# Two attention layers and an MLP on one core: second-layer key projections in other slots, dense bursts of two parts instead of three, wider steps around the layer norms

## The chip, the cores and the metric

The kernel runs on one core of one Trainium2 chip. The metric is the time of one execution on the device in microseconds (us). The engines by the names that the profile uses: PE is TensorE (matmuls), with PEld for its weight loads; DVE is VectorE, ACT is ScalarE, POOL is GpSimd, SP is the queue that issues most of the DMAs.

## The reference

Four batches, 256 queries (width 256), 512 context rows. All is float32 at the interface.

```python
# layer 0: 32 query heads of width 8, 8 key/value heads
q = x @ Wq + bq ; k = ctx @ Wk + bk ; v = ctx @ Wv + bv
out = softmax(q k^T / sqrt(8) + mask) v        # 4 query heads share a key head
x = out @ Wo + bo + x
x = (x - mean(x)) * rsqrt(var(x) + 1e-6) * gamma + beta
# layer 1: 16 heads of width 16
y = layer_norm(x) * ln1_w + ln1_b
q = y @ q_w + q_b ; k = ctx @ k_w + k_b ; v = ctx @ v_w + v_b
h = softmax(where(keymask, q k^T / sqrt(16), lowest)) v @ cproj_w + cproj_b + x
y = layer_norm(h) * ln2_w + ln2_b
return h + gelu_tanh(y @ fc_w + fc_b) @ proj_w + proj_b
```

Keys and values of both layers depend on the context alone, so those of layer 1 can be made at any time; queries of layer 1 need the output of layer 0.

## The kernel before

**Units and slots.** The attention of both layers is cut into 24 units of 8 heads: 16 for layer 0 (4 per batch), then 8 for layer 1 (2 per batch). A unit has 4 steps of 4 slots, so 16 slots; a batch of layer 0 has 64 slots (`BATCH_SLOTS`), layer 0 ends with slot 255 and the attention with slot 383 for its scores. In slot k TensorE does one score matmul (into one of 3 buffers `sc`, L1088), from which VectorE takes the row maxima (L830), and, 32 slots behind (`LAG` = 8 steps), one matmul of the transposed scores shifted by the maxima (into one of 2 buffers `st`, L1108 in layer 0, L1114 in layer 1), from which ScalarE takes the exponentials (L960). In the slot with k % 4 == 1 TensorE multiplies four exponential tiles with the values (L1140, L1143; "PV" below). Slots 0 to 31 thus have scores only: this is the fill. Slots 384 to 417 have no scores.

**The maxima's way.** When a unit's 16 maxima are there, POOL splits them into three bf16 parts (`split_maxima`, L740 to L743, at slot k % 16 == 0), TensorE turns them (the piece "m", L1214, in slot 16n + 19), ScalarE copies them (L1005) and SP writes them by DMA into the rows of the query stack that the shifted matmul of 12 slots later reads.

**Dense work.** Projections, output projections and the MLP are "pieces" between the slots' matmuls: k0, q0, k1_0, k1_1, q1, c0, w0, w1 have 4 parts each (a part of 256 columns, float32), a v has 2, f0 to f3 have 4, p0 and p1 have 8; a (turning the attention's output), y (turning the normed rows), m and o have one. All use one of two PSUM banks `misc`. The function `schedule()` places them: each has a slot from which it is ready (`ready`, from what it depends on plus a distance in slots) and a due slot (`due`); in slots before L1_SLOT + LB = 288 only slots with k % 4 == 3 have credit, and up to `BURST` parts less the small pieces go there; later up to 4 parts go into any slot but the PV one. The four engines and SP walk the slots in the same order, each with its own waits.

**After a projection** (k0, q0, k1, q1) ScalarE copies it twice (L990, L994), POOL splits it into bf16 parts (`split`, L508 to L510), SP writes six DMAs to DRAM (`write`, L526) and later reads the stacked form (`read0`, `read1`).

**Around the layer norms.** w0 in slot t: VectorE adds `xr` (input plus a constant row, made by POOL in `add_bias`, L754, in slot 56 of each batch's 64) and takes moments (L892, L859, L862); POOL makes the inverse deviation (`inv_std`, L748, L749); VectorE centres (L869) in slot t + LN_AT[0]; POOL applies gamma and beta and prepares the residual in three additions (L786, L787, L789); VectorE takes moments again in t + LN_AT[1] and centres in t + LN_AT[2]; then y1 and q1 follow. `load_x(b + 1)` is issued by SP in the slot after w0 of batch b, since `xs` is a single buffer. Layer 1 has one norm after w1, then y2, f, a GELU made of steps on ScalarE and VectorE (`GELU_AT`), and p.

**Fixed order.** On POOL a slot's work goes in this order: `split_maxima`, `clamp` of the mask, `inv_std`, the three additions, the second `inv_std`, `split`, `add_bias`. At the start the pieces of slot -1 run before the attention: k0, q0, v0 to v3 and k1_0 of batch 0 and the flag that says whether the mask is zero (it waits for a 2 MB load and a reduction over it). The weights of layer-1 keys (`wk1`) are loaded by SP right behind the mask.

The slots named in the prediction are those that `schedule()` gives, worked through with the constants before and after. Before, the results are taken, one slot after the last part, in these slots: k1_0 of batches 1 to 3 in 32, 96, 172 and k1_1 of batches 0 to 3 in 44, 60, 112, 188; w0 of batches 0 to 3 in 120, 180, 244, 299; the last piece in 441. After: k1_0 of batches 0 to 3 in 6, 92, 204, 244, k1_1 in 40, 108, 228, 260; w0 in 124, 184, 252, 299; the last piece in 444.

Of the kernel before, what the change touches and what calls it, by code (L numbers as in the profile page):

```python
# [87 lines left out]
PV_AT = 1  # L88
BURST_AT, BURST = 3, 3
WARM = 18  # L90
# [4 lines left out]

LN_AT = (2, 7, 10)
GELU_AT = (2, 3)
MAX_AT = 3
WRITE_AT = 6

# [7 lines left out]
def schedule():  # L108
# [8 lines left out]
    large.append(("c0", 0))  # L117
    first = [(n, 0) for n in ("k0", "q0", "v0", "v1", "v2", "v3", "k1_0", "flag")]
    for op in first:
# [5 lines left out]
    def ready(n, b):  # L125

        last = {0: (b + 1) * NU[0] - 1, 1: L1_FIRST + (b + 1) * NU[1] - 1}
        after = {"k0": lambda: [(("k1_1", b - 2), 10)] if b > 1 else [],
                 "q0": lambda: [(("k0", b), 0), (("q0", b - 1), 12)], "v": lambda: [(("k0", b), 0)], "k1": lambda: [(("k0", b), 0)],
                 "a0": lambda: [(("o", last[0]), 2)] + ([(("q1", b - 1), 0)] if b else []), "w0": lambda: [(("a0", b), 1)],  # L130
                 "y1": lambda: [(("w0", b), LN_AT[2] + (5 if b < B - 1 else 1))], "q1": lambda: [(("y1", b), 1)],
                 "a1": lambda: [(("o", last[1]), 2), (("f3", b - 1) if b else ("q1", B - 1), 0)], "w1": lambda: [(("a1", b), 1)],
                 "y2": lambda: [(("w1", b), LN_AT[0] + 3)], "f": lambda: [(("y2", b), 1)] + ([(("p1", b - 1), 0)] if b else []) + [((f"f{i}", b), 0) for i in range(int(n[1]))],
                 "p": lambda: [(("f3", b), 1 if b == B - 1 else GELU_AT[1] + 1)] + [((f"p{i}", b), 0) for i in range(int(n[1]))], "c0": lambda: []}
        key = n if n in after else n[:2] if n[:2] in after else n[0]
        w = BATCH_SLOTS * (b - 1)
        at = {"k0": w + 2, "q0": w + 10, "v": w + 16, "k1": w + 26 + 16 * (n == "k1_1") if b else 4, "c0": 40}.get(key, 0)
        for op, d in after[key]():
            if op not in used:
                return None  # L140
            at = max(at, used[op] + d)
        return at

    def due(n, b):

        key = n if n in ("k0", "q0", "c0") else n[:2] if n[:2] == "k1" else n[0]
        w = BATCH_SLOTS * (b - 1)
        return {"k0": w + 4, "q0": w + 16, "v": w + BATCH_SLOTS + 16, "c0": 80,
                "k1": w + 36 + 16 * (n == "k1_1") if b else 40}.get(key, (ready(n, b) or 0) + (2 if n[0] in "awy" else 16))

# [20 lines left out]
    while small or large or now:  # L171
# [6 lines left out]
        over = k > LAST_PV  # L178
        if k < L1_SLOT + LB:
            credit = BURST - 1 * len(row) if k % BANKS == BURST_AT else 0  # L180
        else:
            credit = 1 if over else 0 if k % BANKS == PV_AT else 4
# [69 lines left out]
def build(nc, xT, x, ctxT, mask, keymask, keymaskT, Wq0, Wk0, Wv, Wo0, Wq1, Wk1, Wc1, fcw, pjw, cols, rows, eye, out):  # L252
    with ExitStack() as ctx:
# [194 lines left out]
        def freed(ins, n, b):  # L448
            return ins.then_inc(s_me[PLACE[n, b][0]], 1)
# [99 lines left out]
        def _(sp):  # L549
# [93 lines left out]
            sp.dma_start(mk, mask.rearrange("b (t p) k -> p (b t) k", p=P)).then_inc(s_mask, 16)  # L643
            load(2, wk1, Wk1.rearrange("(c p) n -> p c n", p=P))
            for i in range(FIRST):
# [4 lines left out]
            read0(0, 0, 1, s_stu)  # L650
            read0(0, 1, UG, s_st0[0])
            load_ctx(1)
            full(sp, "q0", 0)
# [46 lines left out]
        def _(pool):  # L700
# [68 lines left out]
            for k in range(END):  # L769
# [23 lines left out]
                for i, (at, _, _) in enumerate(SPLITS):  # L793
                    if at >= 0 and split_at(i) == k:
                        split(pool, chain, i)
                b, at = k // (BATCH_STEPS * BANKS), k % (BATCH_STEPS * BANKS)
                if b < B and at == (BATCH_STEPS - 2) * BANKS:
                    add_bias(b)

        @block.vector  # L800
        def _(dve):
# [76 lines left out]
            for t in range(-1, END):  # L878
                if 0 <= t < ALL * BANKS:
                    maxima(t)  # L880
                for n, b in ops_at(t):
# [20 lines left out]
                    if n[0] == "p":  # L902
                        m = full(dve, n, b)
                        q = int(n[1])
                        dve.wait_ge(s_h1r, b + 1)
                        await_(dve, s_out, 16 * QT * b)
                        freed(dve.tensor_tensor(y[:, q, :], m[:, 0:D], res[:, b, q, :], ALU.add), n, b)  # L907
                for n, b in ops_at(t, FC):
                    if b < B - 1:
                        i = int(n[1])  # L910
                        x, w = gelu_pair(i), u[:, i % 2, :]
                        await_(dve, s_g, gelus(n, b) - 2)
                        emptied(dve, b, n)
                        chain.link(dve, dve.tensor_tensor(w, x, x, ALU.mult))
                        dve.scalar_tensor_tensor(w, w, 1.0 / (4.0 * GELU_CUBE), x, ALU.add, ALU.mult).then_inc(s_gu, 1)
                for n, b in ops_at(t - GELU_AT[1], FC):
                    if b < B - 1:
                        i = int(n[1])
                        x, w = gelu_pair(i), u[:, i % 2, :]
                        dve.wait_ge(s_gt, gelus(n, b))  # L920
                        dve.scalar_tensor_tensor(x, w, 1.0, x, ALU.add, ALU.mult).then_inc(s_g, 1)  # L921
                for n, b in ops_at(t - LN_AT[0], ("w0", "w1")):
# [401 lines left out]
```

## Time and profile before

| | us |
|---|---|
| median of 3 runs | 524.0 |
| lowest, highest | 521.5, 524.79 |
| the profiled execution's own time | 526.65 |
| its span, first to last instruction | 524.9 |
| PE busy | 454.6 |
| DVE busy | 324.8 |
| ACT busy | 300.5 |
| POOL busy | 130.0 |
| mean granted TensorE clock | 0.928 |

The profiled execution took 1.75 us more than its span, and 2.65 us more than the median. Busy times are those of engines that run side by side; PE's contain modelled ends of pipelined matmuls. The stages used below begin where VectorE begins the maxima of slots 0, 32, 64, 112, 176, 240 and 320, at 27.09, 60.98, 91.54, 137.98, 207.47, 269.11 and 352.70 us; the reductions of slots 368 and 383 begin at 422.03 and 443.94 us.

### The profile page before, as it was taken

Reading aid. Unit: us, or ns where it says so; the run is one execution under the profiler, and the core shown is the slowest. Engines: PE = TensorE matmul, PEld = TensorE weight load, DVE = VectorE, ACT = ScalarE, POOL = GpSimd, SP = SyncE. Lnnn points to the kernel's source line nnn. Section 1 sums busy time; section 2 is a strip of 40 time slices with the busy share of each in tenths; the row PEclk is TensorE's granted clock in tenths of the full one; section 3 lists DMA queues with packets and bytes.
Section 4 is the critical chain, followed back from the end, with each engine's and each line's share of the span. In section 5 each row is a group of like instructions: output and inputs, shape, how many; then the busy total and the mean of one; then the engine's idle time right before and its main releaser. Section 6 shows DMA issues by size and latency. Waiting matters only on the chain.

```text
span 524.9 us, 7475 instructions
## 1 busy us (share of the span) xinstructions
PE 454.6 (87%) x2675; PEld 208.1 (40%) x2675; DVE 324.8 (62%) x594; ACT 300.5 (57%) x591; POOL 130.0 (25%) x217
## 2 busy tenths in 40 slices
PE   5759899999978999879998999789879997989857
PEld 4423332333312333222232324345547554646645
DVE  4447658766676667856888676756792778126120
ACT  3201367777754777647777666576672666469131
POOL 4144432255241553342015110401200110010010
PEclk9955889999977999978999999899997999999979
DMA  7780663317220075611500028304302000000000
GB/s 234 219 277 0 148 155 85 110 48 148 69 81 3 6 158 139 176 59 38 148 12 18 2 62 235 117 14 143 96 11 94 12 3 0 23 1 0 21 0 21
DMA packets 35292, 41.80 MB, mean 80 GB/s; under 512 B 4017, under 2 KB 30357, under 8 KB 34165
## 3 DMA queue, kind: packets, MB, share of 16 engines
q1 hardware_dynamic: 33052, 39.95, 27.5%
q10 hardware_dynamic: 2200, 1.33, 0.9%
q8 instruction: 24, 0.39, 0.3%
q14 instruction: 16, 0.12, 0.1%
HBM read 25.38 MB, written 15.60 MB: 78 GB/s over the span
## 4 chain that ended last, share of the span: by engine, by line
PE 63%; ACT 11%; DVE 8%; DMA 6%; issue 5%; POOL 4%; SPq 2%; ACTq 0%; POOLq 0%; DVEq 0%
PE sc L1088 11%; PE outp L1140 8%; PE misc L1253 6%; PE st L1108 6%; PE misc L1245 6%; PE misc L1171 5%; ACT pt L960 4%; PE outp L1143 4%; PE st L1114 3%; PE misc L1164 3%; PE misc L1193 3%; DVE mx L830 3%; DMA xs<-in_x 3%; PE misc L1158 3%; PE misc L1218 2%
## 5 line engine op out<-in xcount | busy, mean ns | idle before, releaser
L830 DVE TENSOR_REDUCE mx<-sc 128x1 f32<-128x512 f32 x384 | 246.4, 684 | 116.9 <-PE sc L1088 114.7
L960 ACT ACTIVATE pt<-st 128x512 f32<-128x512 f32 x256 | 145.7, 602 | 83.8 <-PE st L1108 82.8
L1088 PE MATMUL sc<-stack 48*128 48x512 bf16 (+1 forms) x320 | 111.3, 413 | 14.3 <-DVE mx L830 12.2
L960 ACT ACTIVATE pt<-st,kmcol 128x512 f32<-128x512 f32 x128 | 85.0, 689 | 64.0 <-PE st L1114 63.8
L1108 PE MATMUL st<-stack 51*128 51x512 bf16 x256 | 90.3, 399 | 11.8 <-ACT pt L960 9.5
L1140 PE MATMUL outp<-pt,vs 128*9 128x512 f32 x512 | 71.0, 628 | 0.0
L1088 PEld LDWEIGHTS sc<-stack 48*128 48x128 bf16 (+1 forms) x320 | 22.7, 96 | 95.9 <-DVE mx L830 70.3
L740 POOL CAST mparts<-mx 128x16 bf16<-128x16 f32 x24 | 4.7, 196 | 209.3 <-DVE mx L830 209.3
L1171 PE MATMUL misc<-cxT,wk 128*128 128x256 f32 x96 | 31.2, 458 | 10.1 <-DMA wk<-in_Wk 5.3
L1253 PE MATMUL misc<-wmlp,g 128*128 128x256 f32 x128 | 34.1, 420 | 4.8 <-DVE g L921 3.8
L1108 PEld LDWEIGHTS st<-stack 51*128 51x128 bf16 x256 | 19.6, 94 | 40.5 <-ACT pt L960 30.6
L1143 PE MATMUL outp<-pt,vs 128*17 128x256 f32 x512 | 35.0, 387 | 0.0
L1245 PE MATMUL misc<-fT,wmlp 128*128 128x256 f32 x128 | 31.7, 397 | 2.1 <-ACT fT L1011 2.1
L748 POOL TENSOR_SCALAR ve<-mv 128x2 f32<-128x2 f32 x12 | 2.6, 220 | 113.5 <-DVE mv L862 113.3
L1253 PEld LDWEIGHTS misc<-wmlp,g 128*128 128x128 f32 x128 | 26.1, 212 | 10.0 <-issue 6.1
L1114 PE MATMUL st<-stack 99*128 99x256 bf16 x128 | 23.5, 273 | 4.2 <-ACT pt L960 3.7
L1245 PEld LDWEIGHTS misc<-fT,wmlp 128*128 128x128 f32 x128 | 24.4, 199 | 6.5 <-issue 3.2
L1171 PEld LDWEIGHTS misc<-cxT,wk 128*128 128x128 f32 x96 | 19.3, 220 | 19.3 <-issue 10.1
L508 POOL TENSOR_TENSOR pf<-pf,parts 128x512 f32<-128x512 f32 (+1 forms) x18 | 20.8, 1156 | 24.4 <-ACT pf L994 17.5
L907 DVE TENSOR_TENSOR y<-misc,res 128x256 f32<-128x256 f32 x8 | 3.4, 422 | 37.7 <-PE misc L1253 37.7
L1114 PE MATMUL st<-qs,ks 99*128 99x256 bf16 x128 | 25.1, 278 | 1.8 <-ACT pt L960 1.1
L1088 PE MATMUL sc<-ks,qs 100*128 100x512 bf16 x64 | 24.7, 386 | 1.2 <-DVE mx L830 0.9
(93 smaller groups left out, 492.6 us busy)
## 6 DMA issues: line engine op xcount, KB each, us to landing
kd<-parts SPq DMA_DIRECT2D x48, 128.0 KB
qd<-parts SPq DMA_DIRECT2D x45, 128.0 KB
ks<-kd SPq DMA_DIRECT2D x4, 800.0 KB
stack<-kd SPq DMA_DIRECT2D x4, 800.0 KB
stack<-qd SPq DMA_DIRECT2D x6, 384.0 KB, 6.7
cxT<-in_ctxT SPq DMA_DIRECT2D x4, 512.0 KB, 4.6
wmlp<-in_mask SPq DMA_DIRECT2D x1, 2048.0 KB, 9.1
qs<-qd SPq DMA_DIRECT2D x4, 400.0 KB
```

Of the source, the lines that this page charges most:

```text
L508: chain.link(eng, eng.tensor_tensor(a, a, p3[:, 0], ALU.subtract))
L830: dve.tensor_reduce(mx[:, n % 2, c:c + 1], sc[k % SR][:], AX.X, ALU.max, negate=True).then_inc(s_sr, 1)
L960: act.activation(pt[:, s % 3, j, :], stb[k % TR][:], ACT.Exp, bias=bias).then_inc(s_ex, 1)
L1088: ins = pe.matmul(sc[k % SR][:], left, right, start=True, stop=not more)
L1108: ins = pe.matmul(bank[:], keys0(b)[r, u, kt * P:(kt + 1) * P], queries0(b)[r, h:h + 2, :], start=True, stop=not more)
L1114: ins = pe.matmul(bank[:, i * LQ:(i + 1) * LQ], keys1(n)[r, h, kt * P:(kt + 1) * P], queries1(n)[r, h, :], start=True, stop=True)
L1140: ins = pe.matmul(to, vs[0][:, b, kt, gs, :], pt[:, s % 3, j, :], start=kt == 0, stop=kt == KT - 1)
L1143: ins = pe.matmul(to[:, i * LQ:(i + 1) * LQ], vs[1][:, b, kt, u * UH + 2 * j + i, :], pt[:, s % 3, j, i * LQ:(i + 1) * LQ], start=kt == 0 ...
L1158: return pe.matmul(m[:, t * D:(t + 1) * D], fT[:, c, t * P:(t + 1) * P], w[:, c, :], start=c == 0, stop=c == C - 1)
L1171: return pe.matmul(m[:, h], w(c), cxT[:, b % 2, c, h], start=c == 0, stop=c == C - 1)
L1245: ins = pe.matmul(m[:, k * LQ:(k + 1) * LQ], wfc[:, c, o * P:(o + 1) * P], fT[:, c, :], start=c == 0, stop=c == C - 1)
L1253: ins = pe.matmul(m[:, 0:D], g[:, a, t * P:(t + 1) * P], wpj[:, a, :], start=a == 0, stop=a == FT - 1)
```

## The change

`BURST` goes from 3 to 2, and small pieces no longer take credit from it; in the fill (k < LB = 32) each slot may take one part, in any slot. k1_0 of batch 0 leaves the start and goes into slots 2 to 5, and the load of `wk1` moves behind the first stack reads on SP. The other second-layer keys get ready and due slots from `K1_AT`: those of batch 1 lie in slots 87 to 107, of batch 2 in 199 to 227, of batch 3 in 235 to 259. `LN_AT` goes from (2, 7, 10) to (3, 10, 14). `add_bias` of batch b moves from slot 56 of that batch to slot 8 of the next (slots 72, 136, 200, 264). An f waits three slots behind the f before the last one, p one slot more behind f3, and VectorE does the last GELU step of an earlier f before the first step of a new one.

```diff
--- before.py
+++ after.py
@@ -86,16 +86,19 @@
 BATCH_SLOTS = BATCH_STEPS * BANKS
 L1_SLOT = L1_FIRST * UNIT_SLOTS
 PV_AT = 1
-BURST_AT, BURST = 3, 3
+BURST_AT, BURST = 3, 2
 WARM = 18
 SPACING = 6
 EV_AT = 2
 EVACUATE = [(STEPS * n + STEPS - 1 + LAG + 1) * BANKS + EV_AT for n in range(len(UNITS))]
 LAST_PV = EVACUATE[-1]
 
-LN_AT = (2, 7, 10)
+LN_AT = (3, 10, 14)
 GELU_AT = (2, 3)
+
+K1_AT = (2, BATCH_SLOTS + 20, 3 * BATCH_SLOTS + 4, 3 * BATCH_SLOTS + 36)
 MAX_AT = 3
+XR_AT = 8
 WRITE_AT = 6
 
 PARTS = {"k0": 4, "q0": 4, "v": 2, "k1": 4, "q1": 4, "c0": 4, "a": 1, "y": 1, "w": 4, "f": 4, "p": 8, "m": 1, "o": 1, "flag": 1}
@@ -115,7 +118,7 @@
     for b in range(B):
         large += [(n, b) for n in ("a0", "w0", "y1", "q1", "a1", "w1", "y2", "f0", "f1", "f2", "f3", "p0", "p1")]
     large.append(("c0", 0))
-    first = [(n, 0) for n in ("k0", "q0", "v0", "v1", "v2", "v3", "k1_0", "flag")]
+    first = [(n, 0) for n in ("k0", "q0", "v0", "v1", "v2", "v3", "flag")]
     for op in first:
         order.append(op)
         pieces.setdefault(-1, []).extend((*op, a) for a in range(parts_of(op[0])))
@@ -130,11 +133,12 @@
                  "a0": lambda: [(("o", last[0]), 2)] + ([(("q1", b - 1), 0)] if b else []), "w0": lambda: [(("a0", b), 1)],
                  "y1": lambda: [(("w0", b), LN_AT[2] + (5 if b < B - 1 else 1))], "q1": lambda: [(("y1", b), 1)],
                  "a1": lambda: [(("o", last[1]), 2), (("f3", b - 1) if b else ("q1", B - 1), 0)], "w1": lambda: [(("a1", b), 1)],
-                 "y2": lambda: [(("w1", b), LN_AT[0] + 3)], "f": lambda: [(("y2", b), 1)] + ([(("p1", b - 1), 0)] if b else []) + [((f"f{i}", b), 0) for i in range(int(n[1]))],
-                 "p": lambda: [(("f3", b), 1 if b == B - 1 else GELU_AT[1] + 1)] + [((f"p{i}", b), 0) for i in range(int(n[1]))], "c0": lambda: []}
+                 "y2": lambda: [(("w1", b), LN_AT[0] + 3)], "f": lambda: [(("y2", b), 1)] + ([(("p1", b - 1), 0)] if b else []) + [((f"f{i}", b), GELU_AT[1] if i + 2 == int(n[1]) else 0) for i in range(int(n[1]))],
+                 "p": lambda: [(("f3", b), 1 if b == B - 1 else GELU_AT[1] + 2)] + [((f"p{i}", b), 0) for i in range(int(n[1]))], "c0": lambda: []}
         key = n if n in after else n[:2] if n[:2] in after else n[0]
         w = BATCH_SLOTS * (b - 1)
-        at = {"k0": w + 2, "q0": w + 10, "v": w + 16, "k1": w + 26 + 16 * (n == "k1_1") if b else 4, "c0": 40}.get(key, 0)
+        second = 16 * (n == "k1_1")
+        at = {"k0": w + (8 if b == 1 else -6), "q0": w + 10, "v": w + 16, "k1": K1_AT[b] + second, "c0": 40}.get(key, 0)
         for op, d in after[key]():
             if op not in used:
                 return None
@@ -146,7 +150,7 @@
         key = n if n in ("k0", "q0", "c0") else n[:2] if n[:2] == "k1" else n[0]
         w = BATCH_SLOTS * (b - 1)
         return {"k0": w + 4, "q0": w + 16, "v": w + BATCH_SLOTS + 16, "c0": 80,
-                "k1": w + 36 + 16 * (n == "k1_1") if b else 40}.get(key, (ready(n, b) or 0) + (2 if n[0] in "awy" else 16))
+                "k1": K1_AT[b] + 12 + 16 * (n == "k1_1")}.get(key, (ready(n, b) or 0) + (2 if n[0] in "awy" else 16))
 
     bank_of, bank_free, last_bank, now = {}, [0, 0], (len(first) - 1) % 2, None
     for i, op in enumerate(first):
@@ -176,8 +180,10 @@
             row.append((n, b, 0))
             finish((n, b), k)
         over = k > LAST_PV
-        if k < L1_SLOT + LB:
-            credit = BURST - 1 * len(row) if k % BANKS == BURST_AT else 0
+        if k < LB:
+            credit = 1 - len(row)
+        elif k < L1_SLOT + LB:
+            credit = BURST if k % BANKS == BURST_AT else 0
         else:
             credit = 1 if over else 0 if k % BANKS == PV_AT else 4
         while credit > 0:
@@ -641,7 +647,6 @@
             sp.wait_ge(s_w[6], 16 * W_COUNT[6])
             sp.wait_ge(s_w[0], 16 * W_COUNT[0])
             sp.dma_start(mk, mask.rearrange("b (t p) k -> p (b t) k", p=P)).then_inc(s_mask, 16)
-            load(2, wk1, Wk1.rearrange("(c p) n -> p c n", p=P))
             for i in range(FIRST):
                 sp.wait_ge(s_hi, i + 1)
                 write_pairs(sp, i, HIGH[i])
@@ -649,6 +654,7 @@
             write_pairs(sp, 0, LOW[0])
             read0(0, 0, 1, s_stu)
             read0(0, 1, UG, s_st0[0])
+            load(2, wk1, Wk1.rearrange("(c p) n -> p c n", p=P))
             load_ctx(1)
             full(sp, "q0", 0)
             load_xT(1)
@@ -793,8 +799,8 @@
                 for i, (at, _, _) in enumerate(SPLITS):
                     if at >= 0 and split_at(i) == k:
                         split(pool, chain, i)
-                b, at = k // (BATCH_STEPS * BANKS), k % (BATCH_STEPS * BANKS)
-                if b < B and at == (BATCH_STEPS - 2) * BANKS:
+                b = k // BATCH_SLOTS - 1
+                if 0 <= b < B and k % BATCH_SLOTS == XR_AT:
                     add_bias(b)
 
         @block.vector
@@ -905,6 +911,12 @@
                         dve.wait_ge(s_h1r, b + 1)
                         await_(dve, s_out, 16 * QT * b)
                         freed(dve.tensor_tensor(y[:, q, :], m[:, 0:D], res[:, b, q, :], ALU.add), n, b)
+                for n, b in ops_at(t - GELU_AT[1], FC):
+                    if b < B - 1:
+                        i = int(n[1])
+                        x, w = gelu_pair(i), u[:, i % 2, :]
+                        dve.wait_ge(s_gt, gelus(n, b))
+                        dve.scalar_tensor_tensor(x, w, 1.0, x, ALU.add, ALU.mult).then_inc(s_g, 1)
                 for n, b in ops_at(t, FC):
                     if b < B - 1:
                         i = int(n[1])
@@ -913,12 +925,6 @@
                         emptied(dve, b, n)
                         chain.link(dve, dve.tensor_tensor(w, x, x, ALU.mult))
                         dve.scalar_tensor_tensor(w, w, 1.0 / (4.0 * GELU_CUBE), x, ALU.add, ALU.mult).then_inc(s_gu, 1)
-                for n, b in ops_at(t - GELU_AT[1], FC):
-                    if b < B - 1:
-                        i = int(n[1])
-                        x, w = gelu_pair(i), u[:, i % 2, :]
-                        dve.wait_ge(s_gt, gelus(n, b))
-                        dve.scalar_tensor_tensor(x, w, 1.0, x, ALU.add, ALU.mult).then_inc(s_g, 1)
                 for n, b in ops_at(t - LN_AT[0], ("w0", "w1")):
                     if n == "w0":
                         if b > 0:
```

## Rows read from the trace of the kernel before

**Rows 1.** The page, part 1: TensorE's busy time, share and instructions.
```profile
PE 454.6 (87%) x2675; PEld 208.1 (40%) x2675; DVE 324.8 (62%) x594; ACT 300.5 (57%) x591; POOL 130.0 (25%) x217
```

**Rows 2.** Windows by stage: busy time and instructions of each engine, PEclk, DMA share, GB/s.
```profile
27.09:60.98 33.89, 26.98 (x70) 10.90 (x69) 19.79 (x32) 3.96 (x12) 12.14 (x19) 0.60 0.47 141
60.98:91.54 30.56, 28.04 (x156) 9.42 (x154) 21.62 (x38) 21.75 (x45) 11.81 (x14) 0.94 0.52 123
91.54:137.98 46.44, 44.49 (x264) 15.73 (x262) 32.33 (x57) 33.76 (x73) 18.46 (x29) 1.00 0.43 106
137.98:207.47 69.49, 60.55 (x342) 20.15 (x340) 46.65 (x89) 45.86 (x96) 26.43 (x38) 0.90 0.27 66
207.47:269.11 61.64, 54.40 (x314) 16.19 (x312) 45.69 (x89) 41.09 (x84) 17.76 (x33) 0.92 0.35 100
269.11:352.70 83.59, 75.87 (x472) 29.43 (x471) 61.17 (x122) 55.52 (x103) 18.84 (x35) 0.98 0.24 69
352.70:444.50 91.80, 82.17 (x596) 48.60 (x595) 65.25 (x117) 56.45 (x103) 10.52 (x25) 0.96 0.17 53
```

**Rows 3.** Timeline and DMA issues of the start and fill (start us, us, what, idle before).
```profile
25.49 0.43 SPq L551 DMA_DIRECT2D cxT<-in_ctxT  x1
...
32.26 2.90 PE L1171 MATMUL misc<-cxT,wk 128*128 128x256 f32 x6 [3.81 <-DMA cxT<-in_ctxT]
...
42.48 2.93 PE L1164 MATMUL misc<-xTs,wq 128*128 128x256 f32 x6
...
wk<-in_Wk SPq DMA_DIRECT2D x1, 256.0 KB, 9.3
```

**Rows 4.** Timeline, PE: PV sets of layer 0 that begin groups, one burst of parts.
```profile
102.89 1.04 PE L1140 MATMUL outp<-pt,vs 128*9 128x512 f32 x8
...
106.43 1.04 PE L1140 MATMUL outp<-pt,vs 128*9 128x512 f32 x8
...
207.52 1.05 PE L1140 MATMUL outp<-pt,vs 128*9 128x512 f32 x8
...
210.90 1.05 PE L1140 MATMUL outp<-pt,vs 128*9 128x512 f32 x8
...
213.00 1.56 PE L1171 MATMUL misc<-cxT,wk 128*128 128x256 f32 x6
...
252.85 1.04 PE L1140 MATMUL outp<-pt,vs 128*9 128x512 f32 x8
...
255.75 1.05 PE L1140 MATMUL outp<-pt,vs 128*9 128x512 f32 x8
```

**Rows 5.** Timeline, PE and POOL: waits behind the residual input and the layer norms.
```profile
149.98 1.70 PE L1140 MATMUL outp<-pt,vs 128*9 128x512 f32 x8
...
153.97 1.89 PE L1140 MATMUL outp<-pt,vs 128*9 128x512 f32 x8
...
160.00 0.27 PE L1214 MATMUL misc<-identb,mparts 128*48 128x128 bf16 x1 [1.40 <-POOL mparts L743]
...
163.18 1.37 PE L1140 MATMUL outp<-pt,vs 128*9 128x512 f32 x8
...
152.46 1.27 POOL L754 TENSOR_TENSOR xs<-xs,c 128x512 f32<-128x512 f32 x1 [2.91 <-DMA xs<-in_x]
...
223.00 0.39 PE L1108 MATMUL st<-stack 51*128 51x512 bf16 x2 [1.38 <-DMA stack<-mrows]
...
227.40 0.61 PE L1088 MATMUL sc<-stack 48*128 48x512 bf16 x1 [2.82 <-DVE mx L830]
```

**Rows 6.** Timeline, slots 301 to 307: POOL's three additions, then the maxima.
```profile
331.33 1.27 POOL L786 TENSOR_TENSOR h<-z,row 128x512 f32<-128x512 f32 x1 [0.92 <-DVE z L869]
...
336.43 0.22 PE L1214 MATMUL misc<-identb,mparts 128*48 128x128 bf16 x1 [1.92 <-POOL mparts L743]
```

**Rows 7.** Timeline, PE, layer 1: waits for the normed rows and the GELU.
```profile
370.54 0.63 PE L1152 MATMUL misc<-ident,z 128*128 128x128 f32 x4 [1.05 <-DVE z L869]
...
393.66 3.75 PE L1253 MATMUL misc<-wmlp,g 128*128 128x256 f32 x8 [1.88 <-DVE g L921]
```

## The prediction

> **What bounds the kernel now.** I read the page's busy shares first: TensorE is busy 87% of the span [rows 1]. Then a table of windows by stage, with edges at the slots where the change cuts [rows 2]. TensorE is the busiest engine in every stage, at 80% (fill) to 96% (slots 64 to 111), while VectorE has 19.8 of 33.9 us in the fill and 32.3 of 46.4 us in slots 64 to 111. Two things are to be seen there. Where dense parts are many, TensorE's work is the time. And the last columns but two give the granted clock: 0.60 in the fill, 0.90 and 0.92 in slots 112 to 239, that is stretches at half clock (1.2 instead of 2.4 GHz). At a mean clock c a stretch of length L has (1 - c)/0.5 of L at half clock: 27 us in the fill, 3.7 us in slots 32 to 63, 13.9, 9.9 and 7.3 us in the stages with 0.90, 0.92 and 0.96. The timeline then shows where TensorE stands and for whom [rows 5 to 7].
>
> **Prices.** A group is the four slots from one PV set to the next. With no part it takes 255.75 - 252.85 = 2.90 us, with a burst of three parts 106.43 - 102.89 = 3.54, with an m piece and one part 210.90 - 207.52 = 3.38 [rows 4]. A part costs TensorE 1.56/3 = 0.52 us at full clock [rows 4] and 2.93/3 = 0.98 at half [rows 3]. A group with two parts is not in the trace: it lies between 2.90 and 3.54, and by TensorE's work at 3.54 - 0.52 = 3.02; I take 3.1. So a four-part job costs 3.54 + 2.90 = 6.44 us as 3 + 1 and 6.2 as 2 + 2, a gain of 0.24. The larger effect is where parts go. Counted from the planner's slots (projection and value parts, before to after): start 20 to 16, fill 17 to 21, slots 32 to 63 15 to 11, 64 to 111 25 to 19, 112 to 175 28 to 26, 176 to 239 14 to 18, 240 to 319 13 to 21.
>
> **Start: 0.** The four parts of k1_0 leave a place that ends with the mask flag anyway. Their cover is the wait for that reduction. TensorE now idles there and the 18 warming matmuls may run at half clock, but slot 2 has a later wait.
>
> **Fill: -3.5.** The first dense part used to wait for the next context: issued at 25.49, used at 32.26 after 3.81 us of idling [rows 3]. Now the first part is k1_0 in slot 2, and its 256 KB of weights are issued in that same place on SP, behind the stack reads; the context's load is 0.5 us later but wanted only in slot 11. Half the bytes in the same place: I take arrival at 31.0. Bounds: at once (no wait, 3.5 us less) and 25.49 + 9.3 = 34.8, the landing that this load has today behind the mask [rows 3]. From there 21 parts come in single slots. A slot with a part is worth an estimated 1.4 us at half clock (0.98 and a score matmul) and 0.75 at full, an empty one VectorE's 0.62 (19.79/32 [rows 2]). All at half clock: 21 x 1.4 + 2 for the wider value parts + 9 x 0.62 = 37, slot 32 at 68. Full clock after the first eight parts: 13 x 0.75 + 8 x 1.4 + 5.6 + 0.8 = 27, slot 32 at 58. Before, TensorE had gaps after every burst, and 27 us of the fill stayed at half clock. One part a slot leaves no gap in slots 11 to 14 and 16 to 20, so I take 57.5 against 60.98. The page "TensorE: Matmul & The Clock Gate" of the Trainium skill (Part 1, the clock gate) says that sustained matmul activity raises the clock and idling lowers it. By it the first stretch, slots 2 to 5, would already raise it and slot 32 would come at 55.8; this trace agrees only in part, since its fill, busy as it is, has a mean clock of 0.60 [rows 2].
>
> **Slots 32 to 63: -3.5.** Four parts less, three of them the wider values: -2.3. The 3.7 us at half clock came from the crowd at the end of the fill: without it -1.2.
>
> **Slots 64 to 111: -3.8.** Six parts less at 0.52: -3.1; three jobs as 2 + 2: -0.7.
>
> **Slots 112 to 175: -5.2.** Here the residual input bites. POOL stands 2.91 us for `xs` at its `add_bias` of slot 120 (load issued only after w0), with the three norm additions and the maxima of slot 128 queued behind; TensorE then waits 1.40 us at the m piece, at half clock, and that one group takes 163.18 - 153.97 = 9.21 us, the one before it 3.99 [rows 5]. In slot 136 the load has had eleven slots. The groups go to 4.4 (3.38 + 1.0 for the norm on VectorE) and 3.1: -4.8, -0.9. Two parts less and four jobs as 2 + 2: -0.8, -1.0. New: z moves to slot 127, right ahead of `split_maxima` of slot 128, on POOL's queue. From the first addition to the m piece it is 336.43 - 331.33 = 5.1 us [rows 6]; TensorE gets there an estimated 2.5 slots after z (2.8 us), so it waits 2.3 (bounds: 0, and 4.3 if it is three slots ahead): +2.3.
>
> **Slots 176 to 239: -3.5.** POOL's input wait ends TensorE's 2.82 us for the maxima [rows 5]: -2.8. Of the 9.9 us at half clock most follow it: -2.9. Four parts more, all of them into groups with slack: +0.7. The 1.38 us for the maxima's rows [rows 5] is a DMA behind the two stack reads in slots 174 to 176, which stay, and TensorE comes sooner: +1.5.
>
> **Slots 240 to 319: +5.9.** Eight parts more: +4.2 if nothing hides them, 0 if empty groups hide all; from slot 256 the scores are those of layer 1, with less slack: +2.6. w0 of batch 2 moves to 252, its z to 255, again just ahead of a `split_maxima`: the wait of 2.3 appears at the m of slot 259, where none was. For batch 3 z goes from 301 to 302 and the 1.92 us in slot 307 [rows 6] become 2.9: +1.0.
>
> **From slot 320: -5.4.** y2 waits 1.05 us for z and p0 1.88 us for the last GELU step [rows 7]. z moves one slot and y2 two, so the gap grows by a slot (0.8 us): -2.4 for three batches. p0 gets a slot more, in two batches: -1.4. Of 7.3 us at half clock some four follow p0's wait: -2.1. At the end p1 of batch 2 stands as one lump of eight behind the last PV set: +0.5. The tail of batch 3 keeps its order.
>
> **Half clock anew: +4.0.** The new waits (slots 131, 259, 307) and the one for the rows can each pull the clock down, as at 153.97. I charge 1.0 each, a fifth of that group's excess of 4.8.
>
> **Sum.** -3.5 - 3.5 - 3.8 - 5.2 - 3.5 + 5.9 - 5.4 + 4.0 = -15.0 us: 511.65 against the profiled execution's 526.65 (span 524.9 and 1.75 around it), which is 2.65 above the median. On the median of 524.0 it is 509.0.
>
> **Rivals.** (a) *ScalarE or VectorE is the floor, not TensorE's parts.* A job costs ScalarE two copies and groups could be no shorter for having fewer parts. Then -2.3, -3.8, -1.8 of the sum go: 517. For it: the empty group's 2.90 us is well above TensorE's own work. Against: TensorE's 96% in slots 64 to 111 [rows 2]. (b) *The clock rises in the first dense stretch and stays.* Fill 1.7 better and no charge for half clock: 509.0 - 1.7 - 4.0 = 503.3. This is the page's rule at work; against it stands the 0.60. (c) *The weights come late*, at 34.8: +3.8, 512.8. (d) *Slower: TensorE stays at half clock.* Place: the whole fill and the three m pieces behind POOL's additions. Slot 32 at 68 instead of 57.5: +10.5. Each m wait drags its group as at 153.97, 4.8 instead of 1.0: +11.4. Together 509.0 + 21.9 = 530.9. It decides from 15 us, that is the fill at half clock and at least two of the three. For it: the fill is at 0.60 now, with more parts to come. Against: all these stretches are dense, and the old ones had gaps.
>
> **Chances.** My forecast 0.48, (a) 0.18, (b) 0.14, (c) 0.08, (d) 0.12. The measurement tells about 1% (5.2 us) from no change. Faster by more: most of my case and (c), all of (b), half of (a), 0.73. Slower by more: (d) less a bit, 0.11. Within: the rest, 0.16. The range goes from 498 (b, with no new m waits either) to 523 (my case with the fill at half clock and the m waits at their upper bound).
>
> **What would show it.** Right: slot 32's maxima begin at 56 to 59 us and the clock rises in slots 11 to 20; groups with two parts near 3.1 us; POOL has no wait for `xs`; slots 112 to 175 take 64 us; new waits of some 2 us stand at the m pieces of slots 131 and 259, from the maxima's parts; slots 240 to 319 are longer than 83.6; p0's wait is near 1. Wrong: a fill beyond 62 us, groups of two parts at 3.4 or more, a DMA named ahead of k1_0 after 33 us, or m waits over 4 us with half clock behind.

## The result and the profile after

The changed kernel takes 537.27 us (median of 4 runs, 530.31 to 549.31) against 524.39 for the kernel before: a ratio of 1.0204, with a 95% interval of 1.0127 to 1.0281. The profiled execution took 540.38 us, its span is 538.5. The ratios here and below leave out executions more than 1.5% longer than the shortest of the same kernel, here 540.38 and 549.31 us, with mean clocks of 0.892 and 0.872 against 0.916 and 0.907, so they can differ from what the medians give. The forecast was 509.0 with a range to 523.

The page of the changed kernel, part 1 and the granted clock of part 2 (40 slices):

```profile
PE 474.9 (88%) x2675; PEld 210.2 (39%) x2675; DVE 324.7 (60%) x594; ACT 301.5 (56%) x591; POOL 130.9 (24%) x217
...
PEclk9865599899998999998995559979998999999859
```

TensorE is busy 20 us longer than in [rows 1], with the same 2675 matmuls; VectorE and ScalarE have what they had. Two stretches of fives and sixes among the clock's 40 digits say where to look: slices 3 to 5 and 22 to 24.

The windows by stage, edges at the maxima of the same slots as in [rows 2] (columns as there):

```profile
26.40:69.09 42.69, 39.04 (x78) 12.90 (x77) 21.19 (x32) 6.34 (x18) 6.94 (x12) 0.56 0.33 100
69.09:95.27 26.18, 24.77 (x150) 8.08 (x147) 21.24 (x38) 19.14 (x38) 10.93 (x16) 1.00 0.55 128
95.27:140.93 45.66, 42.51 (x251) 13.85 (x249) 32.11 (x58) 33.63 (x71) 16.97 (x27) 0.96 0.41 97
140.93:205.64 64.71, 57.17 (x338) 19.34 (x336) 46.20 (x89) 44.67 (x95) 24.84 (x36) 0.97 0.29 68
205.64:264.72 59.08, 52.53 (x322) 16.64 (x320) 46.03 (x89) 42.84 (x86) 18.79 (x33) 0.97 0.24 76
264.72:370.44 105.72, 95.53 (x486) 34.15 (x484) 61.53 (x121) 57.25 (x106) 24.83 (x42) 0.79 0.29 87
370.44:455.60 85.16, 81.08 (x615) 48.28 (x615) 62.80 (x116) 57.49 (x106) 10.97 (x25) 0.98 0.19 57
```

| slots | before | after | difference | forecast |
|---|---|---|---|---|
| 0 to 31 (fill) | 33.89 | 42.69 | +8.8 | -3.5 |
| 32 to 63 | 30.56 | 26.18 | -4.4 | -3.5 |
| 64 to 111 | 46.44 | 45.66 | -0.8 | -3.8 |
| 112 to 175 | 69.49 | 64.71 | -4.8 | -5.2 |
| 176 to 239 | 61.64 | 59.08 | -2.6 | -3.5 |
| 240 to 319 | 83.59 | 105.72 | +22.1 | +5.9 |
| from 320 | 172.2 | 168.1 | -4.1 | -5.4 |

The forecast's column leaves out the +4.0 that was charged for half clock. The remaining 0.7 us is an earlier start of slot 0. Four stages came within 1.3 us of the forecast; slots 64 to 111 gained 0.8 us instead of 3.8. The fill and slots 240 to 319 lost 31 us between them, and both have a long stretch at half clock. Windows of these two:

```profile
31.40:68.90 37.50, 36.80 (x71) 12.09 (x71) 18.62 (x28) 6.30 (x17) 6.80 (x11) 0.50 0.23 74
283.90:321.40 37.50, 36.25 (x100) 9.45 (x100) 14.17 (x28) 13.35 (x25) 6.80 (x15) 0.50 0.07 22
```

That is 75 us at 1.2 GHz, with TensorE busy 98 and 97% of the time by the profile, whose ends of matmuls are modelled. The first stretch begins in the fill. The changed kernel's timeline of its start (PE; start us, us, what, idle before):

```profile
29.52 0.67 PE L1177 MATMUL misc<-cxT,wk 128*128 128x256 f32 x2 [2.94 <-DMA wk<-in_Wk]
...
37.74 1.22 PE L1177 MATMUL misc<-cxT,wk 128*128 128x256 f32 x2
38.89 0.60 PE L1094 MATMUL sc<-stack 48*128 48x512 bf16 x1
39.43 1.22 PE L1177 MATMUL misc<-cxT,wk 128*128 128x256 f32 x2
```

TensorE waits 2.94 us for the weights at slot 2, and soon after the clock falls. From there a slot with one part of a key or query projection takes 39.43 - 37.74 = 1.69 us, part and score in turn, and the clock stays down for 37.5 us. The second stretch begins at a wait for the maxima's parts. PE at the m pieces of slots 131 and 259, then POOL ahead of the latter:

```profile
160.99 0.23 PE L1220 MATMUL misc<-identb,mparts 128*48 128x128 bf16 x1 [4.12 <-POOL mparts L749]
...
285.15 0.27 PE L1220 MATMUL misc<-identb,mparts 128*48 128x128 bf16 x1 [3.27 <-POOL mparts L749]
```

```profile
280.06 1.27 POOL L792 TENSOR_TENSOR h<-z,row 128x512 f32<-128x512 f32 x1 [1.38 <-DVE z L875]
281.40 1.26 POOL L793 TENSOR_TENSOR h<-h,row 128x512 f32<-128x512 f32 x1
282.75 1.26 POOL L795 TENSOR_TENSOR res<-h,c 128x512 f32<-128x512 f32 x1
283.95 0.20 POOL L746 CAST mparts<-mx 128x16 bf16<-128x16 f32 x1
...
284.79 0.22 POOL L749 TENSOR_TENSOR mparts<-mres,mparts 128x16 bf16<-128x16 f32 x1
```

The three additions of batch 2's norm run from 280.06 to 284.0, and only then comes the split that TensorE waits for: 3.27 us here and 4.12 in slot 131. In slot 259 the clock fell in the middle of the wait, and attention without any dense part (slots 262 to 270) and the sparse parts after it went on at half clock until 321.4.

What the change was right about is in the same trace. PV sets around two groups with two parts each:

```profile
103.98 1.04 PE L1146 MATMUL outp<-pt,vs 128*9 128x512 f32 x8
...
107.09 1.05 PE L1146 MATMUL outp<-pt,vs 128*9 128x512 f32 x8
...
110.21 1.05 PE L1146 MATMUL outp<-pt,vs 128*9 128x512 f32 x8
```

3.11 and 3.12 us, where the estimate was 3.1 between the bounds of [rows 4].

### The profile page after: what moved, and what is told of

Read it like the earlier page. It is cut to its first block, busy times and chain, and to the rows that moved or that the text cites. A ratio compares the mean times of both kernels' runs of the same rounds, so it can differ in the third digit from the quotient of the medians.

```text
span 538.5 us, 7475 instructions
## 1 busy us (share of the span) xinstructions
PE 474.9 (88%) x2675; PEld 210.2 (39%) x2675; DVE 324.7 (60%) x594; ACT 301.5 (56%) x591; POOL 130.9 (24%) x217
## 4 chain that ended last, share of the span: by engine, by line
PE 68%; ACT 10%; DVE 9%; issue 5%; POOL 3%; DMA 3%; SPq 0%; ACTq 0%; POOLq 0%; DVEq 0%
PE sc L1094 13%; PE outp L1146 8%; PE st L1114 6%; PE misc L1177 6%; PE misc L1259 6%; PE misc L1251 5%; PE outp L1149 4%; PE misc L1199 4%; PE misc L1170 4%; ACT pt L966 3%; PE st L1120 3%; DVE mx L836 3%; PE misc L1164 3%; PE misc L1224 3%; DMA wk<-in_Wk 2%
## 5 line engine op out<-in xcount | busy, mean ns | idle before, releaser
L1114 PE MATMUL st<-stack 51*128 51x512 bf16 x256 | 91.4, 406 | 9.1 <-ACT pt L966 8.5
L1146 PE MATMUL outp<-pt,vs 128*9 128x512 f32 x512 | 72.4, 639 | 0.0
L1177 PE MATMUL misc<-cxT,wk 128*128 128x256 f32 x96 | 36.3, 502 | 8.2 <-DMA wk<-in_Wk 8.2
L1149 PE MATMUL outp<-pt,vs 128*17 128x256 f32 x512 | 36.8, 403 | 1.8 <-ACT pt L966 1.8
L1251 PE MATMUL misc<-fT,wmlp 128*128 128x256 f32 x128 | 32.2, 401 | 2.9 <-ACT fT L1017 2.9
L1114 PEld LDWEIGHTS st<-stack 51*128 51x128 bf16 x256 | 19.5, 94 | 38.4 <-ACT pt L966 25.4
L1259 PE MATMUL misc<-wmlp,g 128*128 128x256 f32 x128 | 30.9, 393 | 1.9 <-ACT g L1060 1.0
L1094 PE MATMUL sc<-ks,qs 100*128 100x512 bf16 x64 | 29.0, 453 | 0.5 <-DVE mx L836 0.3
L1199 PE MATMUL misc<-wv,cxT 128*128 128x320 f32 x64 | 27.3, 544 | 0.6 <-ACT pf L996 0.6
L1259 PEld LDWEIGHTS misc<-wmlp,g 128*128 128x128 f32 x128 | 24.5, 198 | 6.7 <-issue 3.3
```

The source lines that it names most:

```text
L1094: ins = pe.matmul(sc[k % SR][:], left, right, start=True, stop=not more)
L1114: ins = pe.matmul(bank[:], keys0(b)[r, u, kt * P:(kt + 1) * P], queries0(b)[r, h:h + 2, :], start=True, stop=not more)
L1146: ins = pe.matmul(to, vs[0][:, b, kt, gs, :], pt[:, s % 3, j, :], start=kt == 0, stop=kt == KT - 1)
L1149: ins = pe.matmul(to[:, i * LQ:(i + 1) * LQ], vs[1][:, b, kt, u * UH + 2 * j + i, :], pt[:, s % 3, j, i * LQ:(i + 1) * LQ], start=kt == 0 ...
L1177: return pe.matmul(m[:, h], w(c), cxT[:, b % 2, c, h], start=c == 0, stop=c == C - 1)
L1199: ins = pe.matmul(m[:, 0:KF[0] + KF[1]], cxT[:, b % 2, a, t * P:(t + 1) * P], wv[:, a, :], start=a == 0, stop=a == C - 1)
```

## The experiments

Twelve kernels, each timed against the kernel before on the same chip. They ran in three groups of four, in the order below; the kernel before had medians of 523.11, 520.28 and 524.08 us in them. The same kernel thus differs by up to 4 us from group to group, so kernels of different groups are compared by their distance to it or by their traces. Stage times are from each kernel's own trace, between the maxima of the same slots.

**Bursts in the fill again.**

```diff
-        if k < LB:
-            credit = 1 - len(row)
+        if k < LB:
+            credit = 3 - len(row) if k % BANKS == BURST_AT else 0
```

> The changed kernel with one edit: in the fill the dense parts again come in bursts of up to three every fourth slot, k1_0 of batch 0 among them; all else as changed. Theory (the clock): the changed kernel's fill stays at half clock from 31.4 to 68.9 us because single parts alternate with score matmuls; bursts of three bring the clock up inside the fill, the maxima of slot 32 begin by 64 us instead of 69, and the median falls by some 6 us, to about 531. Rival (it is the four parts more in the fill, wherever they stand): slot 32 at 67 to 69, median unchanged within 2 us of 537.

529.89 us median, of 521.61 (the profiled execution, mean clock 0.934), 524.22, 535.55 and 536.75 (0.901). Its fill:

```profile
27.40:57.60 30.20, 25.34 (x70) 10.59 (x69) 19.73 (x33) 3.73 (x10) 7.12 (x13) 0.72 0.37 125
```

30.2 us instead of 42.7, with the same late weights and a mean clock of 0.72 instead of 0.56. The edit also leaves 17 parts in the fill instead of 21; four parts at 0.98 us and half clock are some 4 of the 12.5 us, the rest is the clock. Slot 32's maxima begin at 57.55 us, and the theory holds for the fill. The other place gave less trouble here: slots 256 to 287 took 38.4 us with 6.8 us at half clock, where the changed kernel took 51.1 after the same wait of 3.27 us. How long the clock stays down behind that wait is thus not fixed. The four times of this kernel lie in two pairs about as far apart as these two traces are there (12.7 us); that this is the reason is not shown, since neither of the longer executions was profiled.

**Additions behind the maxima.** On POOL one slot later, so that in slots 128 and 256 the split goes first:

```diff
-                for n, b in ops_at(k - LN_AT[0], ("w0",)):
+                for n, b in ops_at(k - LN_AT[0] - 1, ("w0",)):
```

> The changed kernel with one edit: POOL's three additions after the first norm stand one slot later, behind the split of the maxima instead of ahead of it. Theory (a wait pulls the clock down, and sparse work keeps it down): the waits of 3 to 4 us at the m pieces of slots 131 and 259 go, and with them the stretch at half clock from 284 to 321 us; median 517 to 520. Rival (the wait is harmless, layer 1's sparse slots fall to half clock by themselves): the waits go, a long stretch at half clock between slots 256 and 288 stays, median 533 to 537.

519.79 us (518.72 to 521.19), ratio 0.9921 (0.9893 to 0.995): this one edit takes 15 us (by the ratios to the kernel before) to 17 us (by the medians) off the changed kernel. Slots 112 to 175, and 256 to 287:

```profile
143.90:203.30 59.40, 55.61 (x338) 18.83 (x336) 46.22 (x90) 44.70 (x95) 25.01 (x36) 1.00 0.32 74
278.30:310.50 32.20, 31.91 (x154) 10.22 (x146) 23.11 (x45) 22.04 (x43) 10.21 (x16) 1.00 0.09 29
```

59.4 instead of 64.7 us and 32.2 instead of 51.1 (slots 256 to 287), both at full clock throughout. POOL now splits first (the end of the split, the first addition):

```profile
278.76 0.22 POOL L749 TENSOR_TENSOR mparts<-mres,mparts 128x16 bf16<-128x16 f32 x1
278.93 1.27 POOL L792 TENSOR_TENSOR h<-z,row 128x512 f32<-128x512 f32 x1
```

The wait in slot 259 is gone and so is the stretch. The fill stays at 41.8 us, though TensorE waits only 0.96 us for the weights here; the clock falls at 33.5 us, inside 1.96 us of idling in slot 4 that the profile puts down to nothing. Batch 3's additions still stand ahead of slot 304's split (3.17 us at its m piece).

**Matmuls of no use in the fill.**

```diff
+JUNK = {2: 14, 6: 2, 7: 2, 8: 2, 9: 2, 10: 2, 15: 2, 21: 2, 30: 2}
...
+                    for _ in range(JUNK.get(k, 0)):
+                        pe.matmul(stb[0][:], ones[:, 0:P], ones[:], start=True, stop=True)
                     for n, b, a in PIECES.get(k, ()):
```

> The changed kernel with 30 matmuls of no use added in the fill: 14 into a free PSUM bank while slot 2 waits for the weights of layer-1 keys, and two in each of the slots of the fill that have no part. They change no result. Theory (the clock): no gap, no fall; the fill runs at full clock, slot 32 begins at 57 to 60 us, median 526 to 529. Rival (single parts between scores are too thin to hold the clock even without the gap): the clock falls again inside the fill, slot 32 at 66 to 71, median 535 to 540.

531.48 us (520.33 to 536.04), ratio 1.0018 (0.9971 to 1.0065). The fill:

```profile
27.40:58.70 31.30, 30.98 (x106) 11.52 (x107) 21.85 (x32) 6.31 (x18) 6.79 (x11) 1.00 0.41 131
```

31.3 us at full clock from end to end: single parts do hold the clock when it is up, once slot 2 has no gap and the empty slots are filled. A slot with a part of k0 takes 0.95 us instead of 1.69. The added matmuls are not free: each of the eight otherwise empty slots that got two takes 0.86 us instead of 0.60, together some 2 us of the 31.3. Slot 32's maxima begin at 58.7, within the 57 to 60 expected, and the prediction had 57.5. The median missed the 526 to 529: the second place fell in this trace too (50.9 us for slots 256 to 287).

**The same in the kernel before**, 20 matmuls in slot 3 (`JUNK = {3: 20}`):

> The kernel before with 20 matmuls of no use added in slot 3, where TensorE waits 3.8 us for the context of batch 1. Theory (the clock): the fill's 27 us at half clock begin with that gap; without it the fill takes 26 to 28 us instead of 33.9 and the median is 516 to 519. Rival (the fill's gaps between bursts bring it down anyway): fill 33 to 35 us, median 523 to 526.

523.61 us, ratio 0.998 (0.9943 to 1.0018). The rival holds on the time. The fill took 31.8 us, between the theory's 26 to 28 and the rival's 33 to 35, and it still had 13.7 us at half clock, beginning at 39.6, long after the gap. Bursts with gaps between them thus lose the clock without that wait, so the one wait was not the only cause. What it adds cannot be told: in the three kernels below that have the fill of the kernel before (the input's addition moved, alone, with bursts of two, and with the MLP's edits) it took 32.0, 30.9 and 33.4 us, with 20.5, 17.1 and 23.9 us at half clock.

**Both edits together** (bursts of three in the fill, additions behind the maxima):

> The changed kernel with both edits that brought something: bursts of up to three in the fill, and POOL's three additions one slot later, behind the split of the maxima. Theory (two separate places lose the clock, and their costs add): fill 30 us as with the first edit alone, slots 112 to 176 59 to 60 us and slots 256 to 288 32 us as with the second; median 506 to 511. Rival (time saved in the fill comes back as another fall of the clock later on): 515 to 520.

508.93 us (507.36 to 510.28), ratio 0.979 (0.9708 to 0.9872). Fill 29.2, slots 256 to 287 32.3: the costs add. That the median is the forecast's 509.0 is chance in part. The kernel before was at 520.28 in this group, so the gain is 11.4 us where 15.0 were forecast.

**Additions behind the maxima, single parts held up by the matmuls of no use:**

> The changed kernel with POOL's additions one slot later and with the 30 matmuls of no use in the fill, whose single parts stay. Theory (the gap at slot 2 is what loses the clock in the fill, and one part a slot holds it once it is up): fill 31 us, median 507 to 512, within 3 us of the kernel with bursts of three. Rival (bursts are better than single parts even at full clock): over 3 us slower than that kernel.

505.62 us (503.19 to 506.67), ratio 0.9734 (0.9656 to 0.9812): 3.3 us better than with bursts, where I had allowed 3 either way. Slots 32 to 111 take 70.6 us instead of 75.8: the four parts that bursts push out of the fill stand there, and the clock is at half for 6.8 us.

**The norm's distances back to 2, 7, 10.**

```diff
-LN_AT = (3, 10, 14)
+LN_AT = (2, 7, 10)
```

> The changed kernel with only the norm's distances put back to 2, 7, 10 slots. By the planner w0 of batch 2 then falls into slot 244 again and its additions end before slot 256, while w0 of batch 0 stays in 124. Theory (the distances, not the moved keys, put the additions ahead of the maxima): no wait at the m piece of slot 259 and no long half clock in slots 256 to 288 (30 to 33 us instead of 51), a wait of 1 to 2 us left in slot 131; fill still 42; median 518 to 523. Rival (the moved keys and bursts of two do it): wait and stretch stay, median 530 to 540.

526.3 us (526.04 to 527.2), ratio 1.013 (1.0049 to 1.021), above the 518 to 523 that I expected. Slots 256 to 287 take 33.9 us and the m piece of slot 259 has no wait: for batch 2 the distances were the cause, by way of the planner, which then puts w0 in slot 244. In slot 131 the wait stays, and is longer than I said:

```profile
161.47 0.27 PE L1220 MATMUL misc<-identb,mparts 128*48 128x128 bf16 x1 [3.53 <-POOL mparts L749]
```

So both matter: the distance, and the slot that the planner gives to w0. The wide distances also have a use that the narrow ones lack: slots 320 to 383 take 88.5 us here and 85.1 in the changed kernel, with 4.1 and 3.4 us at half clock, and TensorE waits 1.0 us for the normed rows again in slots 334 and 366, as in [rows 7].

**The kernel before with the input's addition moved, alone.**

> The kernel before with one edit: the residual input's addition on POOL in slots 72, 136, 200 and 264 instead of 56, 120, 184 and 248. Theory: POOL's two waits for the input (2.9 and 4.6 us) go, and with them most of the half clock in slots 112 to 240; these 128 slots take 120 to 124 us instead of 131, median 513 to 518. Rival (the maxima's split waits behind the additions anyway): 127 to 131 us, median 521 to 524.

513.68 us (510.83 to 516.09), ratio 0.9898 (0.9812 to 0.9983): a gain of 6.6 us. Slots 112 to 239 take 121.4 us instead of 131.1, as the theory says. Slots 320 to 383 take 88.4 instead of 91.2, with no half clock where the kernel before had 7 us. Of the parts of the change that were tried in the kernel before, this one was worth most.

**With k1_0 and its weights back at the start**, additions behind the maxima:

```diff
-    first = [(n, 0) for n in ("k0", "q0", "v0", "v1", "v2", "v3", "flag")]
+    first = [(n, 0) for n in ("k0", "q0", "v0", "v1", "v2", "v3", "k1_0", "flag")]
```

> The changed kernel with the additions one slot later, and with k1_0 of batch 0 and the load of its weights back at the start; one part a slot stays in the fill. Theory (a gap brings the clock down, and one part a slot does not bring it up): the first part of the fill now waits for the context's load or follows thin slots, the clock falls once and stays down; fill 38 to 42 us, median 517 to 521. Rival (the weights' late load is what spoils the fill): fill 28 to 32 us, median 507 to 511.

517.67 us (515.87 to 521.33), ratio 0.9917 (0.9875 to 0.996), with this fill:

```profile
27.30:69.50 42.20, 39.82 (x73) 12.60 (x73) 20.97 (x32) 5.04 (x16) 8.73 (x14) 0.52 0.30 95
```

42.2 us at 0.52, although the weights are there and two parts fewer stand in the fill. The late load is not what spoils it. Here the clock fell at 28.65 us, when only scores ran, and came back at 76.4, in slots with bursts. In the four traces with single parts and nothing added (this one, the changed kernel, additions behind the maxima, distances back) one part a slot did not bring the clock back for 37.5 to 47.8 us, whatever made it fall.

**Moved addition and bursts of two, in the kernel before** (`BURST` 2 past slot 31):

> The kernel before with the residual input's addition moved and, past the fill, bursts of two parts. Theory (a two-part group costs 3.12 us, so a job of four saves 0.2 to 0.3): slots 64 to 240 take 2 to 4 us less than with the addition alone (167.9), median 510 to 513. Rival (spread parts fill the slack of whole groups): 6 us or more less, median below 508.

517.35 us (513.86 to 520.84), ratio 0.9987 (0.9912 to 1.0062). By the medians it is 6.7 us below the kernel before, as the addition alone was (6.6); by the ratio it is nearer to the kernel before than the addition's 0.9898 (0.9812 to 0.9983), with intervals that overlap. Either way the bursts of two brought nothing, and both ideas of mine missed. Slots 64 to 111 take 43.7 us instead of 46.4, the gain that the prices give: four parts less at 0.52, and 2 + 2 instead of 3 + 1. But the planner now ends w0 of batch 0 in slot 124 instead of 120, and the additions land ahead of slot 128's split:

```profile
152.21 0.27 PE L1215 MATMUL misc<-identb,mparts 128*48 128x128 bf16 x1 [3.53 <-POOL mparts L744]
```

Slots 112 to 239 take 128.4 us instead of 121.4, and had 13.6 us at half clock instead of 6.8. Shorter bursts, with no other edit than the moved addition, make the same fault as the whole change, at the same place.

**Moved addition and the MLP's edits, in the kernel before.**

> The kernel before with the residual input's addition moved and the MLP's edits alone (an f three slots behind the one before the last, p one slot later, the last GELU step first on VectorE). Theory: p0's wait of 1.9 us goes, in two batches, and with it a fall of the clock; slots 320 to 383 take 84 to 86 us instead of 88.4, median 510 to 512. Rival (the parts are only pushed back, and the end is later): no change from 513.7 or above.

513.14 us (510.43 to 514.1), ratio 0.9821 (0.9721 to 0.9921), against 0.9898 (0.9812 to 0.9983) with the addition alone: the intervals overlap, so no difference can be told. Slots 320 to 383 took 87.3 us instead of 88.4, not the 84 to 86 expected, and what follows 81.1 instead of 79.5, with 13.5 us at half clock instead of 6.8. The rival is nearer: p0's wait of 1.88 us falls to 0.60 in slot 351, but a new one of 0.68 stands at a score matmul one slot earlier.

**The best of it**: the matmuls of no use, the additions two slots later (so that batch 3's also follow the split of slot 304), and 16 more matmuls of no use before the last normed rows:

> The best kernel so far (additions behind the maxima, 30 matmuls of no use in the fill), with the additions one more slot later, so that batch 3's also stand behind the maxima of slot 304, and 16 more matmuls of no use while TensorE waits 4.7 us for the last norm. Theory (each wait costs itself and the clock behind it): the wait of 3.2 us at the m piece of slot 307 goes, the last 20 us run at full clock; tail 80 us instead of 83, median 498 to 502. Rival (waits there are covered): 504 to 507.

497.66 us (496.62 to 502.13), ratio 0.9553 (0.9442 to 0.9664), half clock for 20.5 us in all. Slots 288 to 319 take 34.5 us instead of 40.2, and slot 307 has no wait. The last f, 32 matmuls, in the kernel before and here:

```profile
505.27 8.80 PE L1245 MATMUL misc<-fT,wmlp 128*128 128x256 f32 x32 [1.20 <-ACT fT L1011]
```

```profile
478.10 7.14 PE L1252 MATMUL misc<-fT,wmlp 128*128 128x256 f32 x32 [1.20 <-ACT fT L1018]
```

7.14 us instead of 8.80. The kernel before has half clock from 501.8 to 508.6 us, over these matmuls; here the 16 added ones stand in the wait ahead of them, and the clock is up. The tail took 81.9 us instead of the 80 that I expected.

## Why the prediction was wrong

The step that failed is the one headed **Half clock anew**, and with it the choice inside **Fill**; they are one error, the price of the clock behind a wait. The other terms came within 3.0 us.

- *Fill, -3.5, came as +8.8.* The arrival of the weights was right: 29.5 against 31.0. Wrong was "one part a slot leaves no gap in slots 11 to 14 and 16 to 20, so I take 57.5". The maxima of slot 32 began at 69.09; I had worked out 68 for a fill at half clock and gave it to rival (d). In bursts (17 parts) it takes 30.2 us, and with all 21 single parts at full clock 31.3. A slot with a key part took 1.69 us at half clock and 0.95 at full, not 1.4 and 0.75.
- *Slots 240 to 319, +5.9, came as +22.1.* The waits themselves were priced nearly right: at slots 131 and 259 2.3, up to 4.3, which measured 4.12 and 3.27, and at slot 307 2.9, which measured 3.17. The place and mechanism were right: from POOL's first addition to the m piece it is 5.1 us in both, as in [rows 6], and TensorE arrives 1.0 and 1.8 us after that addition, not 2.8. The charge for the clock behind each, 1.0, held for slot 131 (5.3 us lost in slots 112 to 175, of which 4.1 are the wait) and was the mis-sized term for slot 259: 18.8 us lost in slots 256 to 287, of which 15.5 are not the wait. It was 15.4 in the trace with matmuls of no use, and 2.8 in the one with bursts in the fill. Moving the additions behind the split, which ends both waits, returned 15 to 17 us.
- *Slots 32 to 63, 112 to 175 and 176 to 239* (-3.5, -5.2, -3.5) measured -4.4, -4.8, -2.6. The input's wait on POOL is gone, and the experiment with that edit alone shows that it pays in slots 112 to 239. The -0.8 for two parts at 0.52 should have been -1.0, which changes nothing.
- *Slots 64 to 111, -3.8, came as -0.8*, of which one short fall of the clock explains a part: where it did not fall, they took 44.4, a gain of 2.0. The price of a part was right, since TensorE's busy time went from 44.5 to 41.0 us. But some of it came back as waits: TensorE waits for ScalarE's exponentials 3.4 us in six places, before 1.2 us in two and 0.6 us for one of its copies. That is the mechanism of rival (a), at 1.6 us instead of the 3.8 that it took off this stage (lines below).
- *From slot 320, -5.4, came as -4.1*: -6.1 up to slot 383 and +2.0 behind it, where half clock took 17.1 us instead of 10.1. The distances gave 3.4 of it (above), the MLP's edits by themselves nothing that a measurement can tell.

Two of the six waits for ScalarE in slots 64 to 111, from the kernel with the additions behind the maxima (PE):

```profile
101.72 0.39 PE L1114 MATMUL st<-stack 51*128 51x512 bf16 x1 [0.61 <-ACT pt L966]
...
115.71 0.39 PE L1114 MATMUL st<-stack 51*128 51x512 bf16 x1 [0.94 <-ACT pt L966]
```

Just ahead of both, in slots 67 and 83, ScalarE makes the copies of a projection. The first copies are those of k0 of batch 2. The diff moves that projection from slots 67 and 71 to before slot 64, which neither the description of the change nor the prediction names.

Rival (d), the fill and the m pieces at half clock, 530.9 us, is nearest to what happened, and the median is 6 us above it. It is not as it was written: of the three m pieces only the one at slot 259 dragged its surroundings, and that cost more than all three were charged for. What I had against it, that dense stretches have no gaps, was the wrong measure: TensorE was busy 98 and 97% of the two stretches and the clock stayed down. The forecast's own signs of being wrong are there: a fill beyond 62 us and an m wait over 4 us. The Trainium skill ("TensorE: Matmul & The Clock Gate", "HAM oscillation") tells how waits inside a kernel bring the clock down again and again, and a wait did stand ahead of both falls here. The rule in Part 1 of the same page of the Trainium skill ("The HAM clock gate"), that sustained activity brings the clock up, these two stretches do not bear out: with TensorE busy 98 and 97% neither came up for 37.5 us. Why the clock stays down through them, and for 6.8 us in one trace and 37.5 in two behind the same wait, stays open.

## What to carry to other kernels

Where an engine's queue is written out slot by slot, a constant that moves one job by four slots can put a chain of long operations ahead of a short one that everybody waits for; look at what stands on each queue at the new slot, before counting what the move saves. Price a new wait on TensorE by the clock behind it and not by its own length alone: behind three waits of 3.2 to 4.1 us it cost from 1.2 to 15.5 us, most where hardly any dense part followed. Matmuls of no use into a free bank took 11 us off this fill, after some 2 us that they cost themselves in slots that had no wait to hide them; in the kernel before, whose fill had other gaps, they brought nothing that could be told.

## What the runs showed that was not expected

The clock can stay at either level through nearly the same instructions. With one part between two scores TensorE stayed at full clock where it was there, with the empty slots filled (31.3 us for the fill, clock 1.00), and at half clock where it was there (42.2 us, clock 0.52). In one of its ten runs the kernel before with 20 added matmuls took 697.11 us at a mean clock of 0.554, nine tenths of it at half clock, against a median of 523.61: about 566 us more at half clock for 173 us, 0.3 us lost for each. The changed kernel's trace has 40 us more at half clock than that of the kernel before. By that rate, an estimate, it is 12 of the 14 us between the two traces.
